# Selective scan: VectorE joins the state sums of two units, TensorE adds the joined ones

## The edit

GpSimd still adds the two states of a unit. VectorE then adds the sum of an odd unit and that of the even unit before it (`join`, three slots after the odd unit, once in two slots), and TensorE adds the joined sum, one product for two units, four slots after the odd unit. The state ring has five buffers and the decay ring three. A state buffer is free again, if its unit is even, once it has been joined, and if odd, once it has been added. `finish` comes one slot later.

```diff
--- before.py
+++ after.py
@@ -180,7 +180,10 @@
 HS = 2
 PARTS_D = DS // HS
 NH = DT * PARTS_D
-RING = 4
+RING_A = 3
+RING_H = 5
+JOIN_LAG = 3
+SUM_LAG = 4
 
 
 def ssm_stage(core, w, scratch):
@@ -202,8 +205,8 @@
         b_dt = sb("b_dt", [P, DT])
         diag_b = sb("diag_b", [P, DS, QT, P])
         c_all = sb("c_all", [P, DS, T])
-        dA = sb("dA", [P, RING, HS, T])
-        h = sb("h", [P, RING, HS, T])
+        dA = sb("dA", [P, RING_A, HS, T])
+        h = sb("h", [P, RING_H, HS, T])
         xs = sb("xs", [P, 2, DT, T])
         sz = sb("sz", [P, 2, DT, T])
         dt = sb("dt", [P, 2, DT, T])
@@ -261,11 +264,11 @@
 
                     b, n = divmod(s, NH)
                     d, part = divmod(n, PARTS_D)
-                    pe.wait_ge(sem("paired"), s + 1)
-                    if part == 0 and DT * b + d >= 2:
+                    pe.wait_ge(sem("joined"), s // 2 + 1)
+                    if part == 1 and DT * b + d >= 2:
                         pe.wait_ge(sem("y_done"), DT * b + d - 1)
-                    pe.matmul(ps[:, 4 + d % 2, :], core.ident[:, :], h[:, s % RING, 0, :],
-                              start=(part == 0), stop=(part == PARTS_D - 1)).then_inc(sem("summed"), 1)
+                    pe.matmul(ps[:, 4 + d % 2, :], core.ident[:, :], h[:, s % RING_H, 0, :],
+                              start=(part == 1), stop=(part == PARTS_D - 1)).then_inc(sem("summed"), 1)
 
                 def project_out(a, q):
 
@@ -352,8 +355,8 @@
                 for s, k, a, b, c in slots():
                     if live(b):
                         outer(s)
-                    if 0 <= s - 3 < B * NH:
-                        add_states(s - 3)
+                    if 0 <= s - SUM_LAG < B * NH and (s - SUM_LAG) % 2:
+                        add_states(s - SUM_LAG)
                     if live(b) and k in (0, 1):
                         turn_u(b, 2 + k)
                     if live(a) and 5 <= k < 5 + QT:
@@ -386,10 +389,10 @@
                     d, part = divmod(n, PARTS_D)
                     if part == 0:
                         act.wait_ge(sem("u_ready"), DT * b + d + 1)
-                    if s >= RING:
-                        act.wait_ge(sem("scanned"), s - RING + 1)
+                    if s >= RING_A:
+                        act.wait_ge(sem("scanned"), s - RING_A + 1)
                     for i in range(HS):
-                        last = act.activation(dA[:, s % RING, i, 1:T], dt[:, b % 2, d, 1:T], ACT.Exp,
+                        last = act.activation(dA[:, s % RING_A, i, 1:T], dt[:, b % 2, d, 1:T], ACT.Exp,
                                               scale=a_neg[:, d, HS * part + i:HS * part + i + 1])
                     last.then_inc(sem("dA_ready"), 1)
 
@@ -521,15 +524,15 @@
                     if d == 0 and part % 2 == 0:
                         pool.wait_ge(sem(f"c_{part // 2}_loaded"), 16 * (b + 1))
                     pool.wait_ge(sem("scanned"), s + 1)
-                    hs = h[:, s % RING, :, :]
+                    hs = h[:, s % RING_H, :, :]
                     pool.tensor_tensor(hs, hs, c_all[:, HS * part:HS * (part + 1), :], ALU.mult)\
                         .then_inc(sem("weighed"), 1)
 
                 def pair(s):
 
                     pool.wait_ge(sem("weighed"), s + 1)
-                    pool.tensor_tensor(h[:, s % RING, 0, :], h[:, s % RING, 0, :], h[:, s % RING, 1, :], ALU.add)\
-                        .then_inc(sem("paired"), 1)
+                    hs = h[:, s % RING_H, :, :]
+                    pool.tensor_tensor(hs[:, 0, :], hs[:, 0, :], hs[:, 1, :], ALU.add).then_inc(sem("paired"), 1)
 
                 for s in range(B * NH + 1):
                     if s < B * NH:
@@ -545,12 +548,22 @@
 
                     dve.wait_ge(sem("dA_ready"), s + 1)
                     dve.wait_ge(sem("dBx_ready"), s + 1)
-                    if s >= RING:
-                        dve.wait_ge(sem("summed"), s - RING + 1)
-                    dve.tensor_tensor_scan(h[:, s % RING, :, :].rearrange("p s t -> p (s t)"),
-                                           dA[:, s % RING, :, :].rearrange("p s t -> p (s t)"),
+                    if s >= RING_H:
+                        old = s - RING_H
+                        if old % 2:
+                            dve.wait_ge(sem("summed"), old // 2 + 1)
+                        else:
+                            dve.wait_ge(sem("joined"), old // 2 + 1)
+                    dve.tensor_tensor_scan(h[:, s % RING_H, :, :].rearrange("p s t -> p (s t)"),
+                                           dA[:, s % RING_A, :, :].rearrange("p s t -> p (s t)"),
                                            ps[:, HS * (s % 2):HS * (s % 2) + HS, :].rearrange("p s t -> p (s t)"),
                                            0.0, ALU.mult, ALU.add).then_inc(sem("scanned"), 1)
+
+                def join(s):
+
+                    dve.wait_ge(sem("paired"), s + 1)
+                    dve.tensor_tensor(h[:, s % RING_H, 0, :], h[:, s % RING_H, 0, :], h[:, (s - 1) % RING_H, 0, :], ALU.add)\
+                        .then_inc(sem("joined"), 1)
 
                 def normalise(c):
 
@@ -594,7 +607,7 @@
 
                     if d == 0:
                         dve.wait_ge(sem("sz_ready"), b + 1)
-                    dve.wait_ge(sem("summed"), NH * b + PARTS_D * (d + 1))
+                    dve.wait_ge(sem("summed"), (NH * b + PARTS_D * (d + 1)) // 2)
                     y = xs[:, b % 2, d, :]
                     chain(dve.scalar_tensor_tensor(out=y, in0=y, scalar=d_par[:, d:d + 1], in1=ps[:, 4 + d % 2, :],
                                                    op0=ALU.mult, op1=ALU.add))
@@ -623,13 +636,15 @@
                 for s, k, a, b, c in slots():
                     if live(b):
                         scan(s)
+                    if 0 <= s - JOIN_LAG < B * NH and (s - JOIN_LAG) % 2:
+                        join(s - JOIN_LAG)
                     if live(a):
-                        if k == 3:
+                        if k == 4:
                             finish(a, DT - 1)
                         if k == 9:
                             add_out(a)
-                    if live(b) and k in (11, 19, 27):
-                        finish(b, (k - 11) // 8)
+                    if live(b) and k in (12, 20, 28):
+                        finish(b, (k - 12) // 8)
                     if live(c):
                         if k == 0:
                             normalise(c)
```

## The computation

```python
x_dbl = jnp.einsum('ble,se->bls', x_ssm, W_x)
B_mat, C_mat = jnp.split(x_dbl, 2, axis=-1)
A = -jnp.exp(A_log)
dA = jnp.exp(dt[..., None] * A)
dBx = B_mat[:, :, None, :] * dt[..., None] * x_ssm[..., None]

def step(h, inp):
    dA_t, dBx_t, C_t = inp
    h = dA_t * h + dBx_t
    y_t = jnp.einsum('bds,bs->bd', h, C_t)
    return (h, y_t)
...
y = jnp.swapaxes(ys, 0, 1) + D_param * x_ssm
y = y * jax.nn.silu(z)
out = jnp.einsum('ble,de->bld', y, W_out)
return out + x
```

## Baseline

| | before |
|---|---|
| time, median of three runs | 3428.62 us |
| profiled execution: time, span | 3413.96 us, 3411.9 us |
| granted clock of TensorE, mean (share of full speed) | 0.882 |
| TensorE matmul busy | 2559.5 us (75%) |
| VectorE busy | 1795.7 us (53%) |
| GpSimd busy | 1160.2 us (34%) |
| ScalarE busy | 953.5 us (28%) |

### One profiled run, no edit

How to read it: one execution, slowest core, us unless ns; L and a number is a source line. 1 busy time by engine, 2 the same in 40 slices (tenths; PEclk the granted TensorE clock), 3 DMA queues, 4 the chain that set the end, 5 groups by cost and what they waited for, 6 DMA issues and landing times. The chain is left out here.

```text
span 3411.9 us, 55506 instructions
## 1 busy us (share of the span) xinstructions
PE 2559.5 (75%) x21998; PEld 1969.6 (58%) x21998; DVE 1795.7 (53%) x4149; ACT 953.5 (28%) x1792; POOL 1160.2 (34%) x827
## 2 busy tenths in 40 slices
PE   4889898677845788774038988588887497979897
PEld 2667666555634677762015555356565386868786
DVE  2676777533448344223316544322223787887964
ACT  3674655123310222210015544312121111112010
POOL 0778778600000455424710000000000254445463
PEclk9999999888968899997569888799998698989898
DMA  3010101011010799982330000310000000000000
GB/s 107 1 50 1 50 13 38 15 52 38 1 38 1 259 344 343 300 235 66 105 105 2 1 1 2 135 47 19 19 0 0 1 2 2 2 2 2 2 2 26
DMA packets 94064, 207.40 MB, mean 61 GB/s; under 512 B 14592, under 2 KB 49408, under 8 KB 91392
## 3 DMA queue, kind: packets, MB, share of 16 engines
q1 hardware_dynamic: 72272, 145.26, 12.1%
q0 software_dynamic: 16528, 53.17, 5.6%
q10 hardware_dynamic: 5024, 5.60, 0.5%
HBM read 174.45 MB, written 29.53 MB: 60 GB/s over the span
## 5 line engine op out<-in xcount | busy, mean ns | idle before, releaser
L2200 POOL TENSOR_TENSOR pr_hot_w<-pr_hot_tile,pr_w_parts 128x512 bf16<-128x512 bf16 x192 | 324.6, 1716 | 259.6 <-DVE pr_hot_tile L2283 259.6
L550 DVE TENSOR_TENSOR_SCAN ssm_h<-ssm_dA,ps 128x1024 f32<-128x1024 f32 x128 | 290.8, 2280 | 142.9 <-PE ps L256 120.4
L525 POOL TENSOR_TENSOR ssm_h<-ssm_h,ssm_c_all 128x1024 f32<-128x1024 f32 x128 | 310.0, 2422 | 154.7 <-DVE ssm_h L550 154.4
L1744 POOL DMA_INDIRECT moe_xg<-x_rows_scratch,moe_token_row x192 | 189.8, 989 | 297.0 <-PE ps L1769 160.8
L256 PEld LDWEIGHTS ps<-ssm_diag_b,ssm_uT 128*128 128x128 f32 x2048 | 254.0, 197 | 59.2 <-issue 43.5
L2071 PE MATMUL ps<-pr_xT_old,pr_down 128*128 128x128 f32 x2048 | 249.9, 283 | 26.5 <-issue 16.8
L256 PE MATMUL ps<-ssm_diag_b,ssm_uT 128*128 128x128 f32 x2048 | 257.2, 280 | 11.3 <-DVE ssm_h L550 11.3
L2071 PEld LDWEIGHTS ps<-pr_xT_old,pr_down 128*128 128x128 f32 x2048 | 243.0, 198 | 34.3 <-issue 33.3
L1785 PE MATMUL ps<-moe_xgT,moe_weights 128*128 128x128 f32 x1536 | 203.2, 288 | 70.6 <-DMA moe_weights<-L_ffn_experts_dram 64.5
L2098 PE MATMUL ps<-pr_up,pr_act_h 128*128 128x256 f32 x1024 | 233.1, 390 | 9.4 <-DVE pr_act_h L2298 9.4
L1785 PEld LDWEIGHTS ps<-moe_xgT,moe_weights 128*128 128x128 f32 x1536 | 188.4, 200 | 86.0 <-issue 56.1
(11 more groups left out here) (325 smaller groups left out, 4595.1 us busy)
## 6 DMA issues: line engine op xcount, KB each, us to landing
moe_weights<-L_ffn_experts_dram SPq DMA_DIRECT2D x192, 384.0 KB, 6.1
y_rows_scratch<-moe_y SPq DMA_DIRECT2D x96, 256.0 KB, 6.5
ssm_c_all<-xdbl_scratch SPq DMA_DIRECT2D x16, 1024.0 KB, 4.7
ga_cT<-ctx_T_dram SPq DMA_DIRECT2D x4, 1601.0 KB, 6.7
ca_cT<-ctx_T_dram SPq DMA_DIRECT2D x4, 1601.0 KB, 6.7
sa_flipped<-rel_rows_scratch SPq DMA_DIRECT2D x1, 4096.0 KB, 12.8
pr_down<-L_ffn_down_T_dram POOLq DMA_DIRECT2D x1, 4096.0 KB, 19.1
pr_up<-L_ffn_up_dram POOLq DMA_DIRECT2D x1, 4096.0 KB, 27.5
```

What stands on the lines that cost most here:

```text
L525: pool.tensor_tensor(hs, hs, c_all[:, HS * part:HS * (part + 1), :], ALU.mult)\
L550: dve.tensor_tensor_scan(h[:, s % RING, :, :].rearrange("p s t -> p (s t)"), dA[:, s % RING, :, :].rearrange("p s t -> p (s t)"), ps[:, HS ...
L1744: pool.indirect_dma_start(xg[:, i % RX, :], None, x_rows[:, :], bass.IndirectOffsetOnAxis(ap=token_row[:, i:i + 1], axis=0))\
L2200: last = pool.tensor_tensor(hot_w[:, r % 2, part, :, :], hot_tile[:, r % 2, :, :], w_parts[:, part, q, c * CG:(c + 1) * CG].unsqueeze(2) . ...
```

## A guess before measuring

The prediction took TensorE, VectorE or GpSimd to bound a unit, by its place in the batch. It summed 3429 - 20 + 40 + 15 to about 3464 us, range 3418 to 3515.

## On the chip

The edit cost 0.72% of the run time.

The change makes the kernel slower: 3448.74 us against 3422.43 us (medians of eight runs each), a ratio of 1.0072 with an interval of 1.005 to 1.0095 (the ratios here are taken over all runs; the two medians alone give 1.0077). The profiled execution took 3440.79 us, with a span of 3439.0 us.

A forecast was written before the change was run, and what follows sets the result against it.

The forecast's parts named there:

- the direction: Whole kernel: the change makes it slower, chance 0.62; 0.21 within half a per cent, 0.17 faster.
- the gain of 20 us: Scan stage, where TensorE bounds: taking 64 of 128 sums from it saves 20 us, with the wait for VectorE's join counted.
- the 40 + 15 us for the joins: VectorE's added joins: 40 us where it has no idle time in three batches, 15 us in the last batch.
- the 24 to 30 us of their matmuls: About six pairs of units in each of four batches, where TensorE bounds, at 1.0 to 1.3 us a pair, at most.
- the slots where VectorE idles 2.08 us for it: Places where TensorE bounds: scans follow each other at 4.37 us and VectorE idles 2.08 us waiting for TensorE.
- 24 x 1.65 us = 40 us: About eight joins a batch in three batches, during convolution, step sizes and normalisation, where VectorE never idles: 40 us more.
- 10 joins at 1.5 us, 15 us: Last batch, where GpSimd bounds: it must yield to some 10 joins or VectorE waits for it, 15 us more.
- the decay ring of three: Three decay buffers cost little, since ScalarE mostly waits; no size was given.

## Review

### Why the prediction was right, and which of its terms were not

The main cause: the change put VectorE's queue into TensorE's path and got little for it. Joins that VectorE did and nobody read made the distance from the first to the last scan 17.7 us longer (557.4 us with nothing but the rings of three and five buffers, 575.1 us; ratio of the kernel 0.9999 and 1.0087). Letting TensorE's sums wait for these joins, with all 128 sums still there, added 23.6 us (598.7 us, 1.0179). Taking the 64 sums from TensorE then gave back 10.6 us (588.1 us, 1.0102). These three steps are clear of the noise in the whole times too. The rings alone added 3.0 us (0.9999), and having the end of a block (`finish`) one slot later, as the change does, another 1.8 us; these two are within the scatter of a single trace. Together this is the 35.5 us that the change costs between the scans; the whole kernel is 26 us slower by its medians. By the whole times the steps have other sizes: by the ratios about 0, +30, +31, -26 and, for the later end of a block, -10 us, and the last, whose sign differs, is not clear of the noise.

1. The time (3464 us, range 3418 to 3515) and the direction held: 3448.74 us, ratio 1.0072. The sum was right in total and wrong in its parts, and that it came out was luck: the gain of 20 us was a loss of 13.0 us between the scans, and the 40 + 15 us for the joins were 17.7 us, so that two errors of over 30 us nearly cancelled.

2. "I count 20 us" saved by the sums taken from TensorE, less than the 24 to 30 us of their matmuls because the sum now waits for the join. This is the step that failed. The 64 sums gave back 10.6 us and the wait for joins cost 23.6 us: together a loss of 13.0 us between the scans, where a gain of 20 us was predicted. The whole times (1.0087 with unread joins, 1.0102 with the sums removed and waiting) don't show the loss, but that the gain is missing. The prediction took off 4 to 10 us for the wait. It read that TensorE bounds the slots where VectorE idles 2.08 us for it, but did not ask how late a join comes. VectorE does it behind a scan of 2.28 us and, in places, behind the end of a block; TensorE waited 4.07 us for a join in the slots of the step sizes, and 4.12 us at the projection of B and C with the end of a block in its old slot. It also left out the clock: with the change TensorE's granted clock between the first and the last scan fell from 0.98 to 0.90, and of the 70.8 us of sums that were taken from it, its busy time lost only 11.2 us (482.2 to 471.0 us). That TensorE has some time to spare where the sums stand was shown from the other side: of 89.1 us of matmuls added there 36.8 us went into its idle time, and the scans took 18.1 us longer.

3. "24 x 1.65 us = 40 us" for joins where VectorE has no idle time. The cost was there, but it was 17.7 us with joins that nobody read, the last batch included. A join took 1.02 us on average with the change, and 0.67 us in the median, instead of the 1.65 us, which lie near the 1.88 us that another operation of this form took on average before. With a one-operand operation in the joins' place, which takes the 0.67 us that a join takes undisturbed, 12.8 us remained, so most of it is VectorE's time and order, and not the second operand for which VectorE and GpSimd wait for each other.

4. "10 joins at 1.5 us, 15 us" in the last batch, where GpSimd was to bound. This was too high. From the scan of its first unit to that of its last it took 117.3 us before and 119.2 us after. The two operations that had waited over 5 us for GpSimd before (5.14 and 5.13 us) took 0.98 and 0.99 us at the same blocks after, 8.3 us less together, which made up for a part of the joins.

5. That the decay ring of three costs little was right (ratio 0.9999 with the rings alone).

6. The prediction did not mention the end of a block, which comes one slot later. Alone this cost 8.8 us (1.0024): it stands between scan and convolution in a slot where VectorE had no idle time. In the change it was worth 1.8 us, which is not resolved: with the end of a block back in its old slot the kernel was not faster (1.0102), and TensorE waited 4.12 us for a join instead.

What stays open: how much of the 23.6 us the wait would cost at an unchanged clock. The waits in front of the sums hardly grew in all (71.9 to 74.2 us); by TensorE's account 19.1 of the 23.6 us are longer matmuls and 4.5 us idle time. The projections of B and C grew from 11.0 to 20.6 us and the input products from 260.1 to 269.7 us at the same count, so the clock has a large part. But the joins grew in the same step from 58.0 to 71.2 us, and VectorE bounds in places, so their part isn't known. Raising the clock again with added work (0.90 to 0.94) didn't make the kernel faster, which doesn't decide it, since the added work costs time itself. Nor is it known why the stages behind the scan took 2726 to 2763 us in the profiled executions.

### What to carry to other kernels

Taking work from an engine pays where that engine's work ends last, and by how much earlier or later the result comes there, not by the busy time that is removed: 70.8 us of sums were removed here, and the stage became 35.5 us longer. Before giving a step to another engine that takes its instructions in order, look at what stands in front of it in that engine's queue, since the first engine will wait for all of that. Put the new step and its wait in the kernel first, with the result unread or the old work still done: 17.7, 23.6 and -10.6 us between the scans could be read one by one here, while the whole change showed only their sum.

### What the runs showed of the hardware

- TensorE's matmuls got longer by a change that took work from it. Over the scan stage the granted clock went from 0.97 to 0.90 of full speed, which is 2.4 GHz; the lower level, 0.50, is 1.2 GHz. The sums lost 58.6 us (141.7 to 83.1 us), but the input products grew from 257.2 to 272.5 us. Behind single long waits the lower level shows: four matmuls of 512 columns took 3.78 us at 0.50 behind a wait of 3.86 us, and 1.88 us at 1.00 before; 32 matmuls of 32 columns took 6.85 us at 0.50 behind a wait of 2.90 us, and 3.67 us at 0.98 behind one of 1.26 us. The length of the one wait doesn't settle it: with the change the same 32 matmuls took 5.72 us behind a wait of 1.33 us, with the clock at 0.50 from 349.31 to 356.14 us, and the sum behind a wait of 2.83 us at 275.31 us ran at 1.00.
- VectorE operations with both operands in SBUF and GpSimd's operations delay each other, by whole operations: an operation of this form that takes 0.69 us by itself took 5.14 us in the last batch before, until three GpSimd operations in a row were done, and 1.37 us at other places, where it had its turn when one GpSimd operation was done. With 64 such additions GpSimd's 256 operations grew by 23.3 us (483.0 to 506.3 us), and with one-operand operations of the same length in their place they fell back to 481.1 us. The Trainium skill, "SBUF — State Buffer", section "Who interferes with whom", says that a VectorE instruction with two SBUF inputs contends with a GpSimd instruction that reads SBUF, and one with a single SBUF input outside the 2-port modes doesn't; these numbers agree.
